# Layer norm, attention and gated feed-forward on eight cores: squares summed through PSUM, two V banks, early statistics of four tiles, all centring on GpSimd

## What was changed

The squares of tiles 6 to 15 are made in four pieces of 1024 columns, one into SBUF and three into two pairs of PSUM banks, and VectorE adds them with one operand or the output in PSUM. All PSUM is one tensor; the V products use two banks from tile 4 on. Means of tiles 0 to 3 come from an extra product with a column of ones (`mean`), so that their statistics, diagonals and rows are made before their router products. The low halves of the diagonals are made on ScalarE from four small VectorE results. `centre` runs in four pieces of a quarter tile and covers all 16 tiles, and the first weight blocks are loaded once half of the last V product is done. The router scaling and bias, done per tile before, are done once for all tiles in `sparse_first`.

```diff
-CEN_AT = {9: (12, 13), 17: (14, 15)}
...
-        bank = [es.enter_context(nc.psum_tensor(f"pb{i}", [128, 512], F32)) for i in range(8)]
+        pb = es.enter_context(nc.psum_tensor("pb", [128, 4096], F32))
+        bank = [pb[:, 512 * i:512 * i + 512] for i in range(8)]
...
+        psq = [pb[:, 1024:2048], pb[:, 3072:4096]]
+        def tbank(t):
+            return bank[2] if t == NT - 1 else bank[t % 2]
+        def vbank(t):
+            return bank[4 + t] if t < 4 else bank[6] if t == NT - 1 else bank[4 + t % 2]
...
             def centre(t):
                 e.wait_ge(s_rwc, t + 1)
-                x3 = xn4[:, t]
-                e.tensor_tensor(x3, x3, rowb[t % 2][:, 0:128].unsqueeze(1).to_broadcast([128, 32, 128]), ALU.add).then_inc(s_cp, 1)
+                e.wait_ge(s_lg, t + 1)
+                for j in range(4):
+                    x3 = xn4[:, t, 8 * j:8 * j + 8, :]
+                    e.tensor_tensor(x3, x3, mean_row(t).unsqueeze(1).to_broadcast([128, 8, 128]),
+                                    ALU.add).then_inc(s_cp, 1)
...
                 if t == 15:
                     e.wait_ge(s_row, 4)
+                    e.wait_ge(s_rw, 16 * 4)
+                    e.wait_ge(s_cp, 16)
                 x_load(t)
                 if t >= 9:
                     centre(t - 9)
-            for t in range(NT - 9, 10):
+            for t in range(NT - 9, NPC):
                 centre(t)
-            e.wait_ge(s_v, NT)
+            e.wait_ge(s_vh, 1)
             e.dma_start(out=wslot[0][:, 0:2048], in_=wblk[0][:, 0:2048]).then_inc(s_w[0], 16)
             e.dma_start(out=wslot[1][:, 0:2048], in_=wblk[0][:, 2048:4096]).then_inc(s_w[1], 16)
             e.dma_start(out=wslot[2][:, 0:2048], in_=wblk[1][:, 0:2048]).then_inc(s_w[2], 16)
+            e.wait_ge(s_v, NT)
             e.dma_start(out=wtmp, in_=wblk[1][:, 2048:4096]).then_inc(s_w[3], 16)
             e.dma_start(out=c_cos, in_=cosf).then_inc(s_cs, 16)
             e.dma_start(out=c_sin, in_=ssin).then_inc(s_cs, 16)
-            for t in range(10, NPC):
+            for t in range(NPC, NT - 2):
                 centre(t)
             e.wait_ge(s_row, NT)
             e.dma_start(out=c_m32[:], in_=m32).then_inc(s_m32, 16)
+            for t in range(NT - 2, NT):
+                centre(t)
...
+            def add_first(t):
+                e.wait_ge(s_sqx, 48 + 4 * (t - 6) + 2)
+                e.drain()
+                e.tensor_tensor(parw, parw, psq[0], ALU.add).then_inc(s_op1, 1)
+            def add_second(t):
+                e.wait_ge(s_sqx, 48 + 4 * (t - 6) + 3)
+                e.drain()
+                e.tensor_tensor(parw, parw, psq[1], ALU.add).then_inc(s_op2, 1)
+            def add_third(t):
+                e.wait_ge(s_sqx, 48 + 4 * (t - 6) + 4)
+                e.drain()
+                e.tensor_tensor(psq[0][:, 0:512], parw[:, 0:512], psq[0][:, 0:512], ALU.add)
+                e.tensor_tensor(parw[:, 512:1024], parw[:, 512:1024], psq[0][:, 512:1024], ALU.add)
+            def add_fold(t):
+                e.drain()
+                if t >= 8:
+                    e.wait_ge(s_ss, t - 1)
+                e.tensor_tensor(acw[t % 2], parw[:, 512:1024], psq[0][:, 0:512], ALU.add).then_inc(s_acc, 1)
+            def variance(t):
...
+                e.tensor_scalar(nm[:, t:t + 1], pm, -1.0 / DM, None, ALU.mult)
+                e.drain()
+                e.tensor_scalar(m2[:, t:t + 1], nm[:, t:t + 1], nm[:, t:t + 1], None, ALU.mult)
+                e.drain()
+                e.scalar_tensor_tensor(out=nv[:, t:t + 1], in0=pq, scalar=-1.0 / DM, in1=m2[:, t:t + 1],
+                                       op0=ALU.mult, op1=ALU.add)
+                e.drain()
+                e.tensor_scalar(nv[:, t:t + 1], nv[:, t:t + 1], 0.0, None, ALU.min).then_inc(s_var, 1)
...
+            def inverse(t):
                 e.wait_ge(s_sd, t + 1)
                 e.reciprocal(rt[:, t:t + 1], sd[:, t:t + 1]).then_inc(s_rt, 1)
+                e.tensor_copy(hb[:, 0:1], nm[:, t:t + 1])
+                e.drain()
+                e.tensor_copy(hb[:, 1:2], rt[:, t:t + 1])
+                e.tensor_scalar(nml[:, t:t + 1], hb[:, 0:1], nm[:, t:t + 1], -1.0, ALU.subtract, ALU.mult)
+                e.drain()
+                e.tensor_scalar(rtl[:, t:t + 1], hb[:, 1:2], rt[:, t:t + 1], -1.0, ALU.subtract, ALU.mult).then_inc(s_lo, 1)
+            def value_out(t):
...
             for t in range(4):
                 reduce_x(t)
+                variance(t)
+                inverse(t)
             e.wait_ge(s_csv, 4)
-            e.tensor_copy(csv, bank[2][:])
+            e.tensor_copy(csv, bank[2]).then_inc(s_cvc, 1)
+            e.drain()
+            e.wait_ge(s_bv, 16)
+            for t in range(4):
+                value_mean(t)
+                value_out(t)
             e.wait_ge(s_csa, 1)
             e.tensor_copy(csa, bank[3][:, 0:138]).then_inc(s_csc, 1)
-            for t in range(4):
-                stats_x(t)
+            e.drain()
+            token_mean(0)
+            token_mean(1)
             reduce_x(4)
+            token_mean(2)
+            token_mean(3)
+            reduce_x(5)
             for t in range(4, NT - 3):
-                reduce_x(t + 1)
-                stats_x(t)
-            reduce_x(NT - 2)
-            reduce_x(NT - 1)
+                variance(t)
+                value_mean(t)
+                token_mean(t)
+                add_first(t + 2)
+                add_second(t + 2)
+                inverse(t)
+                add_third(t + 2)
+                value_out(t)
+                add_fold(t + 2)
+            add_first(NT - 1)
+            add_second(NT - 1)
+            add_third(NT - 1)
+            add_fold(NT - 1)
             for t in range(NT - 3, NT):
-                stats_x(t)
+                variance(t)
+                value_mean(t)
+                token_mean(t)
+                inverse(t)
+                value_out(t)
...
-                for t in CEN_AT.get(st, ()):
-                    e.wait_ge(s_rwc, t + 1)
-                    x3 = xn4[:, t]
-                    m3 = mrow3[:, 128 * (t - 12):128 * (t - 12) + 128]
-                    e.tensor_tensor(x3, x3, m3.unsqueeze(1).to_broadcast([128, 32, 128]), ALU.add).then_inc(s_cd, 1)
...
+            def squares_wide(t, j0):
+                e.wait_ge(s_x[t], 16)
+                for j in range(j0, j0 + 2):
+                    if j == 0:
+                        e.wait_ge(s_acc, t)
+                    elif j == 1:
+                        e.wait_ge(s_csc, 1)
+                    elif j == 2 and t == 6:
+                        e.wait_ge(s_vadd, 4)
+                    elif j == 2:
+                        e.wait_ge(s_op2, t - 6)
+                    else:
+                        e.wait_ge(s_op1, t - 5)
+                    e.activation((parw, psq[0], psq[1], psq[0])[j], xnt[:, 4096 * t + 1024 * j:4096 * t + 1024 * j + 1024], AF.Square,
+                                 bias=0.0, scale=1.0).then_inc(s_sqx, 1)
...
+            def diagonal(t, i):
...
+                col = (nm, rt, nml, rtl)[i]
+                a = e.activation(dg[:, 128 * i:128 * i + 128], c_id[:], AF.Copy, bias=0.0, scale=col[:, t:t + 1])
...
             def row_copy(t):
                 e.wait_ge(s_row, t + 1)
-                if t >= 2:
+                if t >= 6:
                     e.wait_ge(s_rw, 16 * (t - 1))
-                    e.wait_ge(s_cp, min(t - 1, NPC))
-                pr = bank[2 + t % 2]
-                if t < NPC:
-                    e.copy(rowb[t % 2], pr[:, 0:256]).then_inc(s_rwc, 1)
+                    e.wait_ge(s_cp, 4 * min(t - 1, NPC))
+                pr = tbank(t)[:, 256:512]
+                if t < NT - 2:
+                    e.copy(row_of(t), pr).then_inc(s_rwc, 1)
                 else:
-                    e.copy(mrow3[:, 128 * (t - NPC):128 * (t - NPC) + 128], pr[:, 0:128])
+                    e.copy(mean_row(t), pr[:, 0:128])
                     e.copy(rowb[t % 2][:, 128:256], pr[:, 128:256]).then_inc(s_rwc, 1)
...
             for t in range(4):
                 squares(t)
-            root_diagonals(0)
-            root_diagonals(1)
-            row_copy(0)
-            root_diagonals(2)
-            row_copy(1)
-            root_diagonals(3)
+                if t >= 1:
+                    row_copy(t - 1)
+                root_var(t)
+                for i in range(4):
+                    diagonal(t, i)
+            row_copy(3)
             squares(4)
-            row_copy(2)
-            row_copy(3)
             squares(5)
             for t in range(4, NT - 3):
-                root_diagonals(t)
-                squares(t + 2)
-                if t == NT - 4:
-                    squares(NT - 1)
+                squares_wide(t + 2, 0)
+                root_var(t)
+                diagonal(t, 0)
+                squares_wide(t + 2, 2)
+                for i in range(1, 4):
+                    diagonal(t, i)
                 row_copy(t)
```

(201 more changed lines are left out.)

25 lines of the change are left out of this document (5 added, 20 removed).

## The computation

```python
x = L0_attn_x                       # (4, 2048, 4096)
xn = _layernorm(x, axis=-1)         # mean and variance over 4096, eps 1e-5
s = _L0_attn_ref(xn, wq, bq, wk, bk, wv, bv)   # 32 heads of 128, 8 K/V heads, rope, softmax
g = _silu(_L0_ffn_ref(xn, W_base, b_base, W_router, b_router, lora_A, lora_B))
# ffn: xn @ W_base.T + b_base, plus sparsemax-weighted LoRA experts (8 experts of rank 16)
x = x + s * g
```

## Baseline

| what | before |
|---|---|
| median of three runs | 1813.96 us |
| the profiled execution's own time | 1816.28 us |
| its span (slowest core; cores 1806.9 to 1814.4) | 1814.4 us |
| PE / DVE / ACT / POOL busy, share of the span | 91% / 47% / 53% / 11% |
| core 1, 100 to 300 us: granted clock by 20 us | 0.65 to 1.00 |
| core 1, 300 to 400 us: granted clock by 20 us | 0.79 to 0.97 |

### Profiler output for the unedited kernel

How to read it: one execution, slowest core, us unless ns; L and a number is a source line. 1 busy time by engine, 2 the same in 40 slices (tenths; PEclk the granted TensorE clock), 3 DMA queues, 4 the chain that set the end, 5 groups by cost and what they waited for, 6 DMA issues and landing times.

```text
span 1814.4 us, 35937 instructions; the slowest of 8 cores (1806.9 to 1814.4 us)
## 1 busy us (share of the span) xinstructions
PE 1659.2 (91%) x11424; PEld 922.1 (51%) x11424; DVE 848.2 (47%) x2021; ACT 960.0 (53%) x1513; POOL 203.7 (11%) x241
## 2 busy tenths in 40 slices
PE   2836676689999999999999999999999999999998
PEld 2714343235555555555555555555555555555555
DVE  2598985862435343424254434252543343425252
ACT  2223252136555666665556666655556666666667
POOL 1264514000000000000000000000000000000000
PEclk9968888989999999999999999999999999999999
DMA  9972005034233334343434343333333334333321
GB/s 142 171 137 48 1 1 88 21 71 85 74 75 76 83 86 89 84 86 79 71 77 82 79 91 92 79 87 73 76 78 82 82 86 89 86 88 77 82 63 50
DMA packets 88885, 143.80 MB, mean 79 GB/s; under 512 B 41584, under 2 KB 41600, under 8 KB 86016
## 3 DMA queue, kind: packets, MB, share of 16 engines
q0 software_dynamic: 13968, 61.50, 21.6%
q1 hardware_dynamic: 74736, 80.01, 15.6%
HBM read 177.79 MB, written 16.79 MB: 107 GB/s over the span
## 4 chain that ended last, share of the span: by engine, by line
PE 80%; DVE 9%; DVEq 3%; DMA 3%; issue 2%; ACT 2%; POOL 1%; ACTq 0%; SPq 0%; POOLq 0%
PE pb L867 52%; PE pb L884 13%; PE pb L900 12%; DVE ar L398 5%; DMA ar<-wvp 2%; PE pb L756 2%; DVEq L413 1%; ACT ar L649 1%; DVEq L522 1%; PE pb L870 1%; DMA xnt<-xt 1%; DVE ar L400 1%; POOL xnt L271 0%; DVEq L428 0%; DVE pb L421 0%
## 5 line engine op out<-in xcount | busy, mean ns | idle before, releaser
L867 PE MATMUL pb<-xnt,ar 128*128 128x512 bf16 x4608 | 1174.1, 381 | 0.0
L715 ACT ACTIVATE ar<-pb,cneg 128x512 bf16<-128x512 f32 x1024 | 696.9, 686 | 535.8 <-PE pb L900 528.3
L867 PEld LDWEIGHTS pb<-xnt,ar 128*128 128x128 bf16 x4608 | 452.3, 98 | 443.8 <-issue 11.0
L884 PEld LDWEIGHTS pb<-vt,ar 128*128 128x128 bf16 x4096 | 302.1, 98 | 204.3 <-issue 1.7
L900 PE MATMUL pb<-ar 128*128 128x512 bf16 x1024 | 388.0, 379 | 1.2 <-ACT ar L715 1.2
L884 PE MATMUL pb<-vt,ar 128*128 128x129 bf16 x4096 | 378.6, 220 | 0.6 <-ACT ar L715 0.4
L598 DVE TENSOR_TENSOR ar<-pb,ar 128x512 f32<-128x512 f32 x144 | 99.0, 688 | 159.8 <-PE pb L867 87.5
L398 DVE TENSOR_TENSOR ar<-ar 128x512 f32<-128x512 f32 x112 | 130.4, 1164 | 54.3 <-ACT ar L649 41.3
L604 DVE SCALAR_TENSOR_TENSOR ar<-ar 128x512 bf16<-128x512 f32 x64 | 44.3, 692 | 187.3 <-ACT ar L736 171.2
L499 DVE RECIPROCAL rz<-pb 128x2 f32<-128x2 f32 x128 | 15.3, 160 | 240.8 <-PE pb L884 237.8
L305 POOL TENSOR_TENSOR root<-bnd,c_half 128x1 f32<-128x1 f32 x64 | 36.4, 568 | 769.4 <-DVE bnd L565 769.4
(11 more groups left out here) (104 smaller groups left out, 836.8 us busy)
## 6 DMA issues: line engine op xcount, KB each, us to landing
ar<-rrow SPq DMA_DIRECT2D x144, 256.0 KB, 3.6
ar<-wblk POOLq DMA_DIRECT2D x56, 512.0 KB, 6.5
xnt<-xt POOLq DMA_DIRECT2D x16, 1024.0 KB, 26.8
ar<-xr SPq DMA_DIRECT2D x64, 256.0 KB, 2.9
out<-ar SPq DMA_DIRECT2D x64, 256.0 KB, 2.7
ar<-wblk POOLq DMA_DIRECT2D x16, 544.0 KB, 6.1
ar<-wvp POOLq DMA_DIRECT2D x4, 1024.0 KB, 33.1
ar<-law POOLq DMA_DIRECT2D x1, 1104.0 KB, 25.2
```

Source lines behind the costliest of these rows:

```text
L715: e.activation(exps[n % 4], bank[n % 3][:], AF.Exp, bias=cneg[:, u % 8:u % 8 + 1], scale=RSC).then_inc(s_exp, 1)
L867: mm = e.matmul(ps[:].rearrange("p (t c) -> p t c", c=128), wj, xn4[:, 4 * b:4 * b + 4, j, :], start=j == 0, stop=kind != "G" and j == 31)
L884: mm = e.matmul(bank[3 + k // 2][:, 256 * (k % 2):256 * (k % 2) + 129], exps[m % 4][:, 128 * k:128 * k + 128], vt4[:, i, u // 16, 0:129], ...
```

## Expected

VectorE was taken to pace the prologue's tiles 4 to 12 and bound the fills in the 64 steps. Savings of 25 us (tiles), 6 (start), 4 (tail) and 10 (64 steps) sum to 45: 1769 us, range 1750 to 1792.

## Timing with the edit

New time over old: 0.9672, so faster.

The kernel after takes 0.9672 of the time before (95% interval 0.9647 to 0.9698), about 1755 us against 1814.97 us (median of four runs). Some executions ran at a lower granted clock on one die; they are left out of the ratio. The profiled execution took 1754.97 us, its span is 1753.4 us on core 6 against 1814.4 us, 61.0 us less.

The account below looks back on a forecast made before the run.

Parts of the forecast that it names:

- What paced the kernel: Tiles 4 to 12: VectorE sets 17.75 us a tile, one add taking 8.24 us, not 0.69, during GpSimd centring; PSUM avoids it.
- The length of a tile: Tiles 4 to 12: 9.5 us VectorE work plus about 3 us meeting quarter centrings, 12.8 us a tile, 25 us saved.
- The start: Before tile 4: early statistics start it perhaps 6 us sooner, as tiles 4 and 5 still add in SBUF against four centrings.
- The tail: End of the prologue: earlier weight loads give 4 us.
- The 64 steps: Steps behind the prologue: VectorE bounds the fills; four centrings of 4.4 us leave it, 10 of 17.7 us counted as gain.

## Looking back

### Why the prediction held, and which of its terms did not

**What paced the kernel, and why it got faster: right.** The prediction said that from tile 4 to tile 12 VectorE's adds of squares set the pace, because one add in each tile is held (begun, but standing still) while GpSimd centres, that is, takes the mean off a tile; and that adding out of PSUM takes the adds out of its way. The kernel fell from 1815 to about 1755 us, and the end of this hold is the main cause. With the squares of tiles 6 to 15 added in SBUF again, and everything else as changed, it took about 1810 us (0.9964 of before), and the eight tiles 132.3 us against 81.5 us. The kernel before with the centring of twelve tiles nearly left out took 1727.9 us in one run and needed 82.0 us for the same tiles with its old SBUF adds. The trace of before says the same: GpSimd centred over six of its eight tiles, 17.75 us each, and not over the last two, 10.4 us each. The six holds of 7.55 us make 45.3 us, and the stage gained 45.7. The Trainium skill, "SBUF — State Buffer", section "Who interferes with whom", says that a VectorE instruction with two SBUF inputs contends with a GpSimd instruction that reads SBUF, and that one with at most one SBUF input, outside the two-port modes, does not. The traces agree: 8.24 us for the SBUF add before, 1.22 us every time for the wider adds out of PSUM.

**The length of a tile: mis-sized.** The prediction gave 12.8 us a tile: 9.5 us of VectorE work, and 3 us in which the small operations of the variance and the inverse were to meet GpSimd's quarter pieces. They met nothing: those of one column took 0.13 to 0.22 us while GpSimd was busy for 63.5 of 81.5 us. The work was too high as well: the adds took the predicted 4.5 us a tile, the rest 3.1 and not 5. VectorE was then busy for 60.5 us in eight tiles, 7.6 us each, and TensorE took over at 10.0 us: 6.9 us of V products, 2.0 of router products, 1.1 of sums and rows. The stage gave 45.7 us, where 25 were predicted.

**The start: close in size, by luck.** It was to gain 6 us, with tiles 4 and 5 adding in SBUF against four centrings, each meeting counted as a quarter of a centring. It gained 8.4 us, 129.1 against 137.5 us, but one add stood for 34.5 us over sixteen pieces. With seven eighths of the centring of tiles 0 to 3 left out the start took 97.3 us, and the kernel 1723.4 us in one run, some 31 us less. The start before was held about as long: with its centring nearly left out it took 107.5 us. By these single runs the early statistics and the new order were worth about 10 us, and what centring cost the start grew from about 30 to about 32 us.

**The tail: low by half.** Earlier weight loads were to give 4 us; from tile 12 to the first fill it gave 8.8 us, 29.6 against 38.4. In that stretch before, the centrings of tiles 10 and 11 kept ScalarE's copy of a row waiting for 15.6 us, and VectorE behind ScalarE for 8.6 us, which the prediction did not count. The group of that copy, and VectorE's timeline of before:

```profile
L677 ACT COPY ar<-pb 128x128 f32<-128x128 f32 x4 | 1.1, 266 | 29.8 <-POOL xnt L271 15.6 <-PE pb L785 14.2
```

```profile
294.84 0.16 DVE L427 RECIPROCAL ar<-ar 128x1 f32<-128x1 f32 x1 [8.63 <-ACT ar L654]
```

What the earlier loads and the end of these waits gave each was not tried.

**The 64 steps: wrong.** Taking four centrings of 4.4 us off VectorE was to give 10 of its 17.7 us, with GpSimd's pieces already counted against it. The stage got 2.0 us longer, 89.6 against 87.6. GpSimd's centring of tiles 14 and 15 held VectorE's first copy for rope (the rotary position step) for 14.2 us. With all four centrings back on VectorE the kernel took the same time (0.9652 of before against 0.9672, the intervals overlapping), 88.7 us of it in this stage; with seven eighths of them left out it took 1743.5 us in one run, 78.6 us in this stage. So they cost about 10 us on VectorE, and about 11 us on GpSimd. The same section of the Trainium skill says that a copy can enter a two-port mode and then contends with GpSimd. That this copy was held agrees with it; which mode the copy ran in no trace shows.

The errors of the sum, 20.7 us too little in the tiles, 2.4 in the start and 4.8 in the tail, and 12.0 too much in the 64 steps, leave 61 us saved for the 45 predicted. That 1755 us lies inside 1750 to 1792 is in part luck: with the forecast gain in the 64 steps the kernel would have taken about 1743 us, below the range.

### What to carry to other kernels

When an elementwise VectorE operation is many times its usual length, look for a GpSimd instruction over the same time and count SBUF inputs: an operand in PSUM took the whole hold away here, and the old kernel ran about 87 us shorter with next to no centring on GpSimd. Moving work from VectorE to GpSimd was worth nothing here, where GpSimd held VectorE's next operation on the path: 17.7 us moved gave no gain that can be measured. Ask also what is queued on GpSimd back to back when such an operation begins, as the hold can last for all of it.

### What the hardware showed that was not expected

The hold is not bound to one GpSimd instruction. At 80.1 us an add came 1.3 us after GpSimd had begun, and stood over four centrings of four instructions each and the three DMA issues between them, until the last piece ended. GpSimd's timeline after:

```profile
78.77 8.43 POOL L299 TENSOR_TENSOR xnt<-xnt 128x1024 bf16<-128x1024 bf16 x4
87.15 0.57 POOL L288 DMA_DIRECT2D xnt<-xt  x1
87.74 8.40 POOL L299 TENSOR_TENSOR xnt<-xnt 128x1024 bf16<-128x1024 bf16 x4
...
105.62 8.39 POOL L299 TENSOR_TENSOR xnt<-xnt 128x1024 bf16<-128x1024 bf16 x4
```

With the squares added in SBUF again, GpSimd began at 168.85 us, 0.2 us after a VectorE add had begun at 168.67 us, and there the two took turns piece by piece: the next three adds took 2.39, 2.19 and 2.00 us. GpSimd's timeline of that kernel:

```profile
168.85 9.47 POOL L299 TENSOR_TENSOR xnt<-xnt,ar 128x1024 bf16<-128x1024 bf16 x4 [6.56 <-ACT ar L783]
```

The kernel before took turns as well, where GpSimd began at 112.39 us, 0.1 us after a VectorE add (112.26 us): two adds took 8.22 and 8.17 us over two centrings. VectorE's timeline of before, and then GpSimd's:

```profile
113.11 8.22 DVE L398 TENSOR_TENSOR ar<-ar 128x512 f32<-128x512 f32 x1 [0.16 <-ACT ar L649]
121.43 8.17 DVE L400 TENSOR_TENSOR ar<-ar 128x256 f32<-128x256 f32 x1
```

```profile
112.39 8.40 POOL L271 TENSOR_TENSOR xnt<-xnt,ar 128x4096 bf16<-128x4096 bf16 x1 [7.72 <-ACT ar L675]
...
121.32 7.98 POOL L271 TENSOR_TENSOR xnt<-xnt,ar 128x4096 bf16<-128x4096 bf16 x1
```

In both cases of turns GpSimd began during an add of VectorE's with both inputs in SBUF, and in the lasting hold it did not. Whether it is this that decides was not tried. VectorE's operations on one column, with at most one SBUF tensor input and in part a scalar from SBUF, were never held (0.13 to 0.22 us in sixteen tiles). Size alone is no protection: in the kernel before, an operation on eight columns with two SBUF tensor inputs took 6.22 us during the centring of tile 11, and 0.22 us otherwise.

```profile
295.76 6.22 DVE L432 SCALAR_TENSOR_TENSOR ar<-ar,c_br 128x8 f32<-128x8 f32 x1
```
